# Reordering the start of a vision-transformer block: row mean, class token, first exponential

### What does this kernel compute?

```python
K = jnp.exp(dtA[:, :, None] * t); K = jnp.einsum('chn,hnl->chl', Cc, K)
h = 2.0 * K.real                                  # tokens, C = x
h = concatenate([cls_tok, h], axis=1)
h = h + attn(layernorm(h))   # q: 32 heads, k and v: 8; softmax over the 32 dims e of
                             # scores[b,s,d,e] = sum_h q[b,s,d,h] k[b,s,e,h] / sqrt(32)
h = h + ffn(layernorm(h))    # x W^T + bias + sum_e coeffs*scales * (x A_e) B_e, rank 16 each
```

### What was edited?

On TensorE the row mean's matmuls go ahead of the third expert; the class token's attention product goes from the middle of group 2's queries and keys into the middle of group 1's values; its two transposes go from behind group 2's queries and keys to ahead of them, and the spread of its output by token after ten passes of them. On VectorE the split of the class token goes to before the sums of the query weights, its normalised attention ahead of group 2's low part, and its sum and group 1's weights and attention ahead of group 2's variance and evictions. On ScalarE group 1's values and exponential go ahead of group 2's copy by token. No instruction is added or dropped.

```diff
@@ -49,6 +49,8 @@
 
 
 F1_FIRST, F1_SECOND, V_FIRST, CLS_SPLIT = 2, 16, 14, 8
+
+CLS_HELD = 10
 
 
 C_ID, C_PERM, C_MV, C_MQ, C_MK, C_POW = 0, 128, 256, 260, 264, 268
@@ -872,9 +874,9 @@
                     high(7)
                     h_transposed(2, 0)
                     keys(1)
-                    h_by_token(2, htok[0])
                     values(1)
                     exponential(1)
+                    h_by_token(2, htok[0])
                     attended_hi(1, 1)
                     keys(2)
                     values(2)
@@ -1021,12 +1023,14 @@
                     m.then_inc(s["o_done"], 1)
 
                 def cls_attention_turned():
-
                     pe.wait_ge(s["ot_ready"], 1)
-                    pe.wait_ge(s["sub_done"], 2)
                     for q in range(2):
                         m = nc.tensor.transpose(OT[:, q, :], ot[:, P * q:P * q + P], ident)
                     m.then_inc(s["ott_done"], 1)
+
+                def cls_attention_by_token():
+
+                    pe.wait_ge(s["sub_done"], 2)
                     mm(OTOK[:, :], ident[:, 0:1].to_broadcast([P, P]), ot[:, :], start=True, stop=True).then_inc(s["otok_done"], 1)
 
                 def attention(n):
@@ -1176,8 +1180,8 @@
                     pe.wait_ge(b_in, 16)
                     expert(0)
                     expert(1)
+                    mean()
                     expert(2)
-                    mean()
                     for n in range(3):
                         less_mean(n)
                     whole(3)
@@ -1208,16 +1212,18 @@
                     cls_scores()
                     whole(7)
                     h_transposed(2, scored=True)
-                    values_first(1, 1)
-                    values_second(1)
+                    pe.wait_ge(s["vt_ready"], 1)
+                    run(value_passes(group(1))[:K])
+                    pe.wait_ge(*low_of(7))
+                    cls_attention()
+                    run(value_passes(group(1))[K:]).then_inc(s["v_done"], 1)
                     scores(1)
                     h_by_token(2, 0)
-                    queries_keys_hi(2, 0, 0, K)
-                    pe.wait_ge(*low_of(7))
-                    cls_attention()
-                    queries_keys_hi(2, 0, K, 2 * K)
+                    cls_attention_turned()
+                    queries_keys_hi(2, 0, 0, CLS_HELD)
+                    cls_attention_by_token()
+                    queries_keys_hi(2, 0, CLS_HELD, 2 * K)
                     queries_keys_lo(2, 0)
-                    cls_attention_turned()
                     pe.wait_ge(s["cls_added"], 1)
                     attention(1)
                     values_first(2, 0)
@@ -1583,6 +1589,10 @@
                     low(1)
                     low(2)
                     v.tensor_scalar(negid[:, :], ident, -1.0, None, ALU.mult).then_inc(negid_ready, 1)
+                    dve.wait_ge(cls_in, 2 * 16)
+                    v.tensor_copy(c1p[:, :, 0], clst[:, :]).then_inc(s["cls_split"], 1)
+                    dve.wait_ge(s["cls_split"], 1)
+                    v.tensor_tensor(c1p[:, :, 1], clst[:, :], c1p[:, :, 0].bitcast(F32), ALU.subtract).then_inc(s["cls_split"], 1)
                     for k in range(1, 5):
                         sum_wq(k)
                     centre(0)
@@ -1596,10 +1606,6 @@
                     powers_second(1)
                     centre(4)
                     centre(5)
-                    dve.wait_ge(cls_in, 2 * 16)
-                    v.tensor_copy(c1p[:, :, 0], clst[:, :]).then_inc(s["cls_split"], 1)
-                    dve.wait_ge(s["cls_split"], 1)
-                    v.tensor_tensor(c1p[:, :, 1], clst[:, :], c1p[:, :, 0].bitcast(F32), ALU.subtract).then_inc(s["cls_split"], 1)
                     for n in range(len(PARTS)):
                         if n not in BY_POOL:
                             part_low(n)
@@ -1618,15 +1624,15 @@
                     cls_scores()
                     cls_weights()
                     low(7)
+                    cls_attention()
                     h_lo(2, 0)
                     values(1)
                     scores(1)
-                    cls_attention()
+                    cls_attended()
+                    weights(1)
                     variance_first(2, htok[0])
-                    weights(1)
-                    cls_attended()
+                    attention(1)
                     queries_keys(2)
-                    attention(1)
                     attended(1, 1)
                     powers_first(3)
                     values(2)
```

### What does the profiler show before the change?

One profiled execution on the slowest core, in us unless ns is written; L12 is line 12 of the kernel. 1 busy time (PEld: TensorE's weight loads), 2 busy tenths in 40 slices (PEclk: granted clock), 3 DMA queues, 4 the chain that ended last, 5 costly groups with the idle time before them and its releaser, 6 DMA issues.

```text
span 508.8 us, 12839 instructions
## 1 busy us (share of the span) xinstructions
PE 487.7 (96%) x5349; PEld 442.6 (87%) x5349; DVE 397.1 (78%) x515; ACT 206.3 (41%) x263; POOL 248.0 (49%) x196
## 2 busy tenths in 40 slices
PE   4989879989999999999999999999999999999997
PEld 2435567889999999999999999999999999999997
DVE  6989994798878787778787877777787877776784
ACT  5355825624251645151515452424242425252510
POOL 0137971416766637376757273717161616260324
PEclk9989999999999999999999999999999999999999
DMA  8983002021212120303030302131213121202111
GB/s 341 405 339 103 12 0 41 18 43 34 64 38 58 31 66 18 76 13 84 12 72 25 75 21 63 33 64 34 63 32 63 32 62 31 60 25 58 28 44 52
DMA packets 50538, 34.75 MB, mean 68 GB/s; under 512 B 36120, under 2 KB 44696, under 8 KB 49976
## 3 DMA queue, kind: packets, MB, share of 16 engines
q1 hardware_dynamic: 50200, 33.77, 23.5%
q10 hardware_dynamic: 288, 0.26, 0.2%
HBM read 21.30 MB, written 12.73 MB: 67 GB/s over the span
## 4 chain that ended last, share of the span: by engine, by line
PE 85%; DVE 11%; ACT 2%; issue 1%; DMA 1%; DVEq 0%; SPq 0%; ACTq 0%
PE F L923 34%; PE Q L923 25%; PE T L941 5%; PE T L991 3%; PE HT L950 3%; PE F L1040 2%; PE F L1094 2%; PE Q L1063 2%; PE T L1094 1%; PE F L1051 1%; PE T L1053 1%; DVE wsum L1482 1%; DVE wl L1487 1%; DVE pm L1310 1%; DMA lora_a<-in_fa 1%
## 5 line engine op out<-in xcount | busy, mean ns | idle before, releaser
L923 PE MATMUL F<-fh,hh 128*128 128x256 f32 x504 | 104.5, 288 | 0.0
L923 PE MATMUL F<-fl,hh 128*128 128x256 f32 x504 | 101.3, 282 | 0.0
L923 PE MATMUL Q<-wh,hh 128*128 128x256 f32 x384 | 89.1, 297 | 1.4 <-DVE qk L1352 1.4
L563 POOL TENSOR_TENSOR QA<-qkc,cst 128x1024 f32<-128x1024 f32 x16 | 32.8, 2052 | 110.8 <-DMA qkc<-qk_scratch 94.6
L923 PE MATMUL Q<-wl,hh 128*128 128x256 f32 x384 | 83.0, 282 | 0.0
L923 PEld LDWEIGHTS F<-fh,hh 128*128 128x128 f32 x504 | 77.4, 189 | 2.5
L923 PEld LDWEIGHTS F<-fl,hh 128*128 128x128 f32 x504 | 77.8, 189 | 0.0
L923 PE MATMUL F<-fh,hl 128*128 128x256 f32 x504 | 67.8, 287 | 0.0
L729 ACT ACTIVATE hh<-hw 128x512 fp32r<-128x512 f32 x32 | 20.2, 632 | 115.8 <-DVE hw L1426 114.3
L923 PEld LDWEIGHTS Q<-wh,hh 128*128 128x128 f32 x384 | 63.4, 189 | 2.7 <-issue 1.6
L923 PEld LDWEIGHTS Q<-wl,hh 128*128 128x128 f32 x384 | 63.5, 189 | 0.4
(11 more groups left out here) (253 smaller groups left out, 869.6 us busy)
## 6 DMA issues: line engine op xcount, KB each, us to landing
out_rows<-E SPq DMA_DIRECT2D x60, 128.0 KB, 2.1
stage<-in_wt SPq DMA_DIRECT2D x4, 1024.0 KB, 11.8
ring<-in_wq SPq DMA_DIRECT2D x8, 512.0 KB, 12.2
qk_scratch<-qk SPq DMA_DIRECT2D x16, 256.0 KB
qkc<-qk_scratch SPq DMA_DIRECT2D x32, 128.0 KB, 2.7
wsum<-in_wkv SPq DMA_DIRECT2D x1, 2048.0 KB, 19.7
xc<-in_x SPq DMA_DIRECT2D x32, 64.0 KB, 2.4
lora_a<-in_fa SPq DMA_DIRECT2D x1, 1024.0 KB, 4.9
```

The source lines that it names most:

```text
L563: g.tensor_tensor(QA[:, :, :, :], qkc[:, 0, :, :].unsqueeze(2).to_broadcast([P, B, R, D]), mask_q.unsqueeze(1).unsqueeze(3).to_broadcast([ ...
L923: m = mm(dst[:, at:at + 256], take(t, k), a[:, k, cols.start + at:cols.start + at + 256], start=(n == 0 and at == 0), stop=(n == 3 * K - 1 ...
```

### How long did it take before?

| | us |
|---|---|
| median of 3 runs | 510.23 (509.7 to 511.23) |
| profiled execution | 510.64 |
| span of its trace | 508.8 |
| TensorE busy | 487.7 (96%) |
| VectorE busy | 397.1 (78%) |
| ScalarE busy | 206.3 (41%) |
| GpSimd busy | 248.0 (49%) |

### What did the forecast say?

VectorE, slowed by GpSimd, was taken to set the pace to about 77 us, then hand-overs to 108, with TensorE nearly full after 110; 3.2 + 0.4 + 1.3 = 4.9 us, giving 505.3 us, range 503.6 to 507.2.

### Faster or slower?

The kernel now needs 0.84% less time.

The changed kernel takes 506.41 us (median of 3, 506.3 to 506.89) against 510.23 before: 3.8 us less, a ratio of 0.9916 (95% interval 0.9898 to 0.9934). Measured again on one chip beside the experiments, it takes 506.54 against 510.80 us, ratio 0.9921 (0.9907 to 0.9934). The forecast was 505.3, with a range of 503.6 to 507.2. The profiled execution of the changed kernel took 506.3 us; the span of its trace is 504.5 us, 4.3 less than before.

What follows compares the result with a forecast made beforehand.

Steps and rivals of the forecast that it cites:

- the row mean: On TensorE, its matmuls ahead of the third expert let VectorE begin the low part at 27.7, not 29.34: 1.6 us saved.
- the class token's split: Near 37 us on VectorE: TensorE regains a 1.8 us wait, less 0.2, plus 0.4 before the first group's projection.
- the attention and the exponential: TensorE's waits before group 1's attention and its turn go, 2.5 us; GpSimd's copy for group 2 lets 1.3 survive.
- The other side: VectorE collides longer with GpSimd and waits on the class token's product, delaying the DMA round trip: 511.7 us; slower 0.02.

### Why was the prediction right in its time and wrong in its parts?

The forecast was 4.9 us less, 505.3 us: 1.6 from the row mean, 1.6 and 0.4 from the class token's split, 1.3 from the attention and the exponential. Measured were 506.41 us against 510.23, and 506.54 against 510.80.

**The main cause of the gain is the row mean's move ahead of the third expert.** It ends a wait of VectorE and, in most executions, a fall of TensorE's clock. Moved alone, it took the kernel from 510.75 to 509.02 us in one measurement and from 510.80 to 508.16 in another, where the attention and the exponential moved alone gave 1.3 us (509.46 against 510.75) and the class token's split alone 0.7 us. The trace's difference of 4.3 us (508.8 to 504.5) adds up from stretches: 1.6 us from the earlier low part of the row mean, 1.1 from the clock, 0.1 around the split, 1.6 from group 1's queries and keys to the end, less 0.1 to 0.2 by which VectorE began later in that execution. The executions of all measurements give a like sum: their median span is 508.6 us before at a mean clock of 0.997, 507.4 with the row mean moved alone and the clock still falling, 506.05 where it does not fall, and 504.7 with the whole change.

**The row mean, forecast 1.6 us: right in its mechanism, with a gain that it left out.** Counted from the start of VectorE's last instruction before it (24.43 before, 24.59 after), the low part of the row mean began 4.91 us later in the kernel before and begins 3.28 us later now, 1.6 us less. With the row mean first VectorE stands idle there for 0.03 or 0.04 us in every trace. But the wait varies in the old order: in the four traces that kept it VectorE stood idle for 0.34, 0.63, 0.99 and 1.67 us, and the forecast read the longest of them. What makes it vary is open. Over all executions the step is worth nearer 1.2 us (508.6 to 507.4 us of span with the clock falling in both).

**The granted clock, not in the forecast: 1.1 to 1.4 us.** Before, TensorE's granted clock falls from 1.00 (2.4 GHz) to 0.50 (1.2 GHz) between 32 and 33 us, after 2.4 us without a matmul and the short subtraction of the mean, and the fourth expert takes 5.40 instead of 3.70 us. None of 53 executions of the kernel before, and none of 24 with the split alone or the attention and exponential alone moved, had a mean clock above 0.997; with the row mean ahead (moved alone, in the changed kernel, and in that kernel with the split or ScalarE's order put back) 24 of 34 had 0.999 or 1.0. What the dip costs is shown within one program: two profiled executions of the changed kernel, with the fourth expert at 5.40 and 3.70 us, start h of group 1 (TensorE's product that makes the group's rows) at 54.26 and 53.12 us and have spans of 505.7 and 504.5 us; with the row mean alone moved, eight executions at 0.997 or below have a median span of 507.4 and six at 0.999 or above one of 506.05 us. In these traces it does not act through TensorE, which waits for VectorE again by 53 us, but through GpSimd. TensorE's product behind the fourth expert, and with it ScalarE's copy that GpSimd waits for, comes 1.5 us sooner without the fall, so that GpSimd's product no longer overlaps VectorE's first powers (1.21 instead of 2.29 us). The Trainium skill, "TensorE: Matmul & The Clock Gate", section "What's actually happening", says that the gate sets the clock by how busy TensorE has recently been, and names 1.2 and 2.4 GHz as the two states. The levels and the kernel before agree with it, with 2.36 us idle ahead of the fall; but two zero products put into that idle time kept the clock in only 3 of 12 executions, and not in the profiled one (0.78 from 32 to 38 us), where TensorE had idled 0.50 us; and with the row mean ahead the clock fell in 10 of 34, in its three traces behind 1.04 us without a matmul, which stand in the traces without the fall as well. Why the same program dips in one execution and not in the next is open.

**The split, forecast about 1.6 us at TensorE and 0.4 more behind it: this step failed.** The two instructions fell from 4.55 to 0.33 us, and TensorE's projection of the class token did start 4.18 us sooner. But 1.3 us came back at once as a wait for the low part of the seventh chunk of the feed-forward weight, and group 1's queries and keys start 2.70 us sooner, 0.13 more than h of group 1. The wait of 1.4 us before them, of which the forecast took 0.4 off, stayed. The step took VectorE's 2.26 and 2.29 us for a cost of the two instructions, which was to vanish with them. It was time in which VectorE stood behind GpSimd, and it moved on: with the split out of the way the three following low parts took 8.22 us instead of 5.33, and the next product 2.72 instead of 1.23. Split, low parts and that product together took 11.11 us before and 11.27 after. The evidence: the split put back alone in the changed kernel gave 506.73 us, with the 4.55 us there again and nothing lost beyond the uncertainty (506.41 and 506.54 without that); the split moved alone gained 0.7 us with an interval of 0.1 to 1.2. From h of group 1 to group 1's queries and keys both pairs of traces show 0.1 us (20.90 against 20.78, 20.91 against 20.77). The prediction had named longer collisions with GpSimd as its way to a slower kernel, and then counted none of them in the sum. The Trainium skill, "GPSIMD Engine Reference", section "Specifications", says that GpSimd's SBUF interfaces are shared with VectorE and that contention comes with VectorE instructions that have two SBUF inputs or run in a two-port mode. The trace agrees: beside a busy GpSimd VectorE's products with two SBUF inputs took 2.2 to 2.7 instead of 1.2 us, while those with one input in PSUM (the centring of the weights) took 1.2 us. Nor was the delay always on VectorE's side: GpSimd's product pt took 2.90 us before, where VectorE's took 1.23, and 1.92 after, where VectorE's took 2.72. That the 2.26 us copy with one SBUF input ran in such a mode no run here shows.

**Attention and exponential, forecast 1.3 of 2.5 us: right.** Moved alone they let the turn of group 1's attention come 2.7 us sooner, the scores of group 2 1.0 us sooner and the end 1.5 us sooner by the trace; the time fell by 1.3 us (0.7 to 1.9 by the interval). What holds the rest back is what the forecast named, the queries of group 2, which GpSimd has only after a transfer and finishes 110.79 us into the changed kernel; TensorE waits 1.5 us for them. About 1.0 us of this part hangs on ScalarE's order alone: with the token copy put back ahead of the values and the exponential, the changed kernel took 507.51 us instead of 506.54, and its trace 505.5 instead of 504.5.

**The other side**, 511.7 us through longer collisions between VectorE and GpSimd and a delayed transfer, did not come. The collisions did, and ate the split's gain, but did not reach further.

That the sum of 4.9 us came close to the 3.8 and 4.3 measured is in part luck, because two errors of opposite sign partly cancel: some 1.9 us too much for the split and the wait behind it (0.1 instead of 2.0), 1.1 us too little for the clock.

### What carries over to other kernels?

A tiny instruction with a long duration (here 2.3 us for 8 elements a row) can be a wait and not a cost: moving it handed the wait to its neighbours, so count the work of both engines that collide up to the point that matters. When a wait on a busy engine is removed, look for the next input that this engine needs, and take the smaller of the two gains. And sort the executions of one program by their granted clock before pricing a change at the start of a kernel.

### What had not been expected of the hardware

- The dip of the granted clock near 32 us is a matter of the execution as much as of the program: one program, on one chip, showed it in 3 of 7 executions. It costs 1.1 to 1.4 us at the end, though TensorE itself loses 1.7 us and has slack there.
- In the kernel before, 24 of 53 executions had a mean clock of 0.992 or 0.993 and a median span of 509.3 us, the other 29 one of 0.997 and 508.6 us: the dip has more than one length. In the one trace of such a kernel (attention and exponential moved alone, 0.993) the fall lasts from about 30.5 to 37 us instead of 33 to 36.
- Filling TensorE's idle time with two zero products (1.93 us) left the dip in 9 of 12 executions, by their mean clock, and in the profiled one a new dip to 0.50 appeared at 70 to 72 us.
- A copy of 8 elements a row took 2.26 us beside a busy GpSimd and 0.16 us beside an idle one.
